# Edge attributes of a two-layer GNN in three bf16 parts, and no drain of GpSimd

### What does this kernel compute?

```python
msg_in = concat([x[dst], x[src], edge_attr])                  # 25000 x 144
messages = relu(msg_in @ W_m1 + b_m1) @ W_m2 + b_m2
aggregated = segment_sum(messages, dst)
updated = relu(concat([x, aggregated]) @ W_u1 + b_u1) @ W_u2 + b_u2
x1 = layernorm(x + layer_norm(x + updated, gamma, beta))

agg1 = segment_mean(x1[src], dst)
h = relu(x1 @ W_self1 + agg1 @ W_neigh1 + b1)
agg2 = segment_mean(h[src], dst)
out = layernorm(x1 + h @ W_self2 + agg2 @ W_neigh2 + b2)
```

### Which lines change?

Each f32 attribute is written as the sum of three bf16 numbers, each the rounded rest of the one before; the weights too. VectorE makes the parts of the attributes (`m_split`, four operations a chunk, each part twice, beside one another), and of the weights (once). Four bf16 transposes then bring a chunk's parts to the partitions, in an order in which the six pairs of the first matmul (three parts times weight parts 1 and 2) fill 128 rows, and the three pairs with weight part 3 fill 64 rows of the second. The parts are stored by tile, so both matmuls span all 512 columns. Three `drain()` calls of GpSimd and the one at the end of the program are left out; ahead of the last four scatters only the waits for the dense rows of each are kept.

```diff
-        w_m1e = sb("w_m1e", [P, TC, P])
+        w_e, w_er = sb("w_e", [P, P]), sb("w_er", [P, P])
+        w_e12, w_e2, w_e3 = sb("w_e12", [P, P], BF16), sb("w_e2", [P, P], BF16), sb("w_e3", [H, P], BF16)
+        ident_b = sb("ident_b", [P, P], BF16)
...
-        m_eaT = sb("m_eaT", [P, 2, P])
+        m_eaT = sb("m_eaT", [P, 2, EC], BF16)
...
-        block = ctx.enter_context(nc.Block())
+        block = ctx.enter_context(nc.Block(no_gpsimd_drain=True))
...
-            pool.drain()
             pool.wait_ge(rows_found, 1)
             landed(x1_stored, 32, 2)
...
-            pool.drain()
             landed(h1_stored, 32, 2)
...
             for c in range(NCH):
-                if c == NCH - 1:
-                    pool.drain()
-                elif c >= FINE:
+                if FINE <= c < NCH - 1:
                     dense_landed(c)
-                elif c % 4 == 0:
+                elif c < FINE and c % 4 == 0:
                     dense_landed(c + 3)
...
             def m_in(c):
                 pe.wait_ge(*gathered(c))
-                pe.wait_ge(ea_in[c % 3], count(c, 16, 3))
+                pe.wait_ge(m_split_sb, count(c))
...
-                tr(psE[0][:, 0:P], ea[:, c % 3], ident[:, :])
+                for t in range(TC):
+                    tr(parts_t(t), ea_parts[:, c % 3, t].rearrange("p b k f -> p (b k f)"), ident_b[:, :])
                 transposes(ps, rows, m_T_ps)
...
                 mm(ps[:, :], w_m1[:, :], m_xT[:, c % 3], start=True, stop=False, skip_group_check=True)
-                for t in range(TC):
-                    last = mm(ps[:, t * P:(t + 1) * P], w_m1e[:, t], m_eaT[:, c % 2], start=False, stop=(t == TC - 1),
-                              skip_group_check=True)
-                last.then_inc(m_hid_ps, 1)
+
+                mm(ps[:, :], w_e12[:, :], m_eaT[:, c % 2], start=False, stop=False, skip_group_check=True)
+                mm(ps[:, :], w_e3[:, :], m_eaT[0:H, c % 2], start=False, stop=True, skip_group_check=True).then_inc(m_hid_ps, 1)
...
+                after(V.tensor_copy(w_e12[:, :], w_e[:, :]))
+                after(V.tensor_tensor(w_er[:, :], w_e[:, :], w_e12[:, :], ALU.subtract))
+                after(V.tensor_copy(w_e2[:, :], w_er[:, :]))
+                V.tensor_tensor(w_e3[:, :], w_er[0:H, :], w_e2[0:H, :], ALU.subtract)
+                after(V.tensor_copy(w_e12[H:P, :], w_e2[H:P, :]))
...
+            def m_split(c):
+
+                wait(dve, m_T_ps, count(c - 3))
+                dve.wait_ge(ea_in[c % 3], count(c, 16, 3))
+                v, rows = [ea_parts[:, c % 3, :, :, n] for n in range(3)], attrs(c)
+                twice = lambda ap: ap.unsqueeze(2).to_broadcast([P, TC, 2, EF])
+                after(V.tensor_copy(v[0], twice(rows)))
+                after(V.tensor_tensor(ea_rest[:, :, :], rows, v[0][:, :, 0], ALU.subtract))
+                after(V.tensor_copy(v[1], twice(ea_rest[:, :, :])))
+                V.tensor_tensor(v[2], twice(ea_rest[:, :, :]), v[1], ALU.subtract).then_inc(m_split_sb, 1)
...
             def stage1(m):
                 c = K1 * (m - M1)
+                edge(m_split, c + 1)
                 edge(m_scan, c)
...
                 edge(n_rec2, c)
+                edge(m_split, c + 3)
                 edge(n_x1_, c)
                 edge(n_var1_, c + 1)
                 dense(f_rec2, node_step(m - 1))
+                edge(m_split, c + 2)
                 edge(n_sum, c - 1)
```

More of the change, by code:

```diff
@@ L246, in build_gnn @@
         er = sb("er", [P, RING, BANK])
-        ea = sb("ea", [P, 3, P])
+        ea = sb("ea", [P, 3, TC * EF])
+        ea_parts, ea_rest = sb("ea_parts", [P, 3, TC, 2, 4, EF], BF16), sb("ea_rest", [P, TC, EF])
         same = sb("same", [H + 1, 3, EC])
@@ L289, in build_gnn @@
         er_in, ea_in, line_in, src_in = sems("er_in", RING), sems("ea_in", 3), sems("line_in", 3), sems("src_in", 3)
-        m_T_ps, m_xT_sb, m_eaT_sb, m_hid_ps, m_hid_sb, m_agg_sb, m_u_ps = map(
-            sem, "m_T_ps m_xT_sb m_eaT_sb m_hid_ps m_hid_sb m_agg_sb m_u_ps".split())
+        m_split_sb, m_T_ps, m_xT_sb, m_eaT_sb, m_hid_ps, m_hid_sb, m_agg_sb, m_u_ps = map(
+            sem, "m_split_sb m_T_ps m_xT_sb m_eaT_sb m_hid_ps m_hid_sb m_agg_sb m_u_ps".split())
         count_stored, counts_in, counts_inv, inv_stored = (
@@ L340, in attrs @@
         def attrs(c):
-            return ea[:, c % 3, 0:TC * EF].rearrange("p (t f) -> p t f", f=EF)
+            return ea[:, c % 3].rearrange("p (t f) -> p t f", f=EF)
         raw_lines = [line.rearrange("(a q p) -> q a p", a=2, p=P)
@@ L393, in load_ea @@
             def load_ea(c):
-                wait(sp, m_T_ps, count(c - 3))
+                wait(sp, m_split_sb, count(c - 3))
                 if c == 3:
@@ L477, in _ @@
             sp.dma_start(w_m1[H:P, 0:H], W_m1[0:H, :]).then_inc(edge_w_in, 16)
-            for t in range(TC):
-                sp.dma_start(w_m1e[EF * t:EF * (t + 1), t, 0:H], W_m1[2 * H:2 * H + EF, :]).then_inc(edge_w_in, 16)
+            for lo in (0, H):
+                for n in range(3):
+                    sp.dma_start(w_e[lo + EF * n:lo + EF * (n + 1), 0:H], W_m1[2 * H:2 * H + EF, :]).then_inc(edge_w_in, 16)
             sp.dma_start(w_m2[0:H, :], W_m2).then_inc(edge_w_in, 16)
@@ L763, in edge_weights @@
             def edge_weights():
-                pe.wait_ge(edge_w_in, 16 * 9)
+                pe.wait_ge(edge_w_in, 16 * 11)
                 pe.wait_ge(early_step, E_READY)
@@ L842, in g_o, with parts_t @@
                 rows_out(bank_g(s), [(g_h[:, s % 2], bd_s2[:, :])], g_o_ps, begin=False)
+            def parts_t(t):
+                return psE[0][:, t * H:(t + 1) * H].bitcast(BF16)
             def m_in(c):
                 pe.wait_ge(*gathered(c))
-                pe.wait_ge(ea_in[c % 3], count(c, 16, 3))
+                pe.wait_ge(m_split_sb, count(c))
                 wait(pe, n_x1_sb, count(c - 3))
@@ L910, in q_h_ @@
                 if c == 0:
-                    pe.wait_ge(edge_w_in, 16 * 12)
+                    pe.wait_ge(edge_w_in, 16 * 14)
                 pe.wait_ge(q_T_sb, count(c))
@@ L1127, in m_ea @@
                 wait(act, m_hid_ps, count(c - 2))
-                copy(m_eaT[:, c % 2], psE[0][:, 0:P], m_T_ps, m_eaT_sb, c)
+                copy(m_eaT[:, c % 2], psE[0][:, 0:EC // 2].bitcast(BF16), m_T_ps, m_eaT_sb, c)
             def m_relu(c):
@@ L1305, in _ @@
             V.memset(falls_lane[:], 0.0)
-            for w in (bd_s1, w_m1, w_m1e, w_comb, w_n1, bd_c, bd_u2, bd_s2, pick, ea):
+            for w in (bd_s1, w_m1, w_e, w_comb, w_n1, bd_c, bd_u2, bd_s2, pick, ea_parts):
                 V.memset(w[:], 0.0)
@@ L1321, in _ @@
             V.tensor_tensor(bd_c[:, :], bd_c[:, :], ident[:, :], ALU.add)
+            V.tensor_copy(ident_b[:, :], ident[:, :])
             dve.wait_ge(early_step, E_T)
@@ L1382, in edge_weights @@
                 V.memset(bm1x_c[H:H + 1, :], 1.0)
-                dve.wait_ge(edge_w_in, 16 * 9)
+                dve.wait_ge(edge_w_in, 16 * 11)
                 dve.wait_ge(edge_w_ps, W_MSG)
```

### What did one profiled run look like?

One profiled execution on the slowest core, in us unless ns is written; L12 is line 12 of the kernel. 1 busy time (PEld: TensorE's weight loads), 2 busy tenths in 40 slices (PEclk: granted clock), 3 DMA queues, 4 the chain that ended last, 5 costly groups with the idle time before them and its releaser, 6 DMA issues.

```text
span 1345.3 us, 27468 instructions
## 1 busy us (share of the span) xinstructions
PE 1297.1 (96%) x9282; PEld 1085.1 (81%) x9282; DVE 1077.1 (80%) x2108; ACT 892.7 (66%) x1815; POOL 950.9 (71%) x992
## 2 busy tenths in 40 slices
PE   6899999999999999899999999999999999999994
PEld 5677777877787787699988998888888888888883
DVE  5777777777777777677787776999999998888884
ACT  3466666666666665566656666777777777777773
POOL 6777777777777770776677661777777777777774
PEclk9899999999999999899999999999999999999997
DMA  5344544444554542577777775767766632333331
GB/s 156 74 112 112 114 111 104 112 112 106 107 123 96 115 109 64 142 191 188 181 189 196 187 187 136 187 182 177 181 178 168 180 110 83 99 102 103 102 95 56
DMA packets 298677, 179.18 MB, mean 133 GB/s; under 512 B 233393, under 2 KB 237819, under 8 KB 298517
## 3 DMA queue, kind: packets, MB, share of 16 engines
q1 hardware_dynamic: 265717, 144.78, 41.0%
q0 software_dynamic: 31424, 30.95, 11.2%
q10 hardware_dynamic: 1396, 1.68, 0.4%
HBM read 120.32 MB, written 60.01 MB: 134 GB/s over the span
## 4 chain that ended last, share of the span: by engine, by line
PE 55%; POOL 28%; issue 10%; DVE 2%; DMA 2%; POOLq 1%; SPq 1%; ACT 1%; ACTq 0%; DVEq 0%
POOL er L642 15%; POOL out_rows L731 13%; PE psF L784 9%; PE psE L784 8%; PE psM L777 4%; PE psM L784 4%; PE psG L784 4%; PE psG L835 4%; PE psF L801 3%; PE psF L777 3%; PE psG L777 2%; PE psE L935 1%; PE psM L871 1%; PE psM L860 1%; PE psM L935 1%
## 5 line engine op out<-in xcount | busy, mean ns | idle before, releaser
L642 POOL DMA_INDIRECT er<-in_x,edges x376 | 362.6, 964 | 114.6 <-issue 114.3
L642 POOL DMA_INDIRECT er<-x_rows,rows x196 | 188.8, 963 | 110.8 <-issue 54.8
L642 POOL DMA_INDIRECT er<-h_rows,rows x196 | 188.3, 960 | 87.9 <-issue 58.8
L731 POOL DMA_INDIRECT out_rows<-held,edges x196 | 193.3, 986 | 69.5 <-issue 69.2
L1488 DVE TENSOR_TENSOR_SCAN psM<-same,psM 64x512 f32<-64x512 f32 x98 | 125.1, 1276 | 10.1 <-DMA inv<-inv_line 4.8
L784 PE MATMUL psM<-bd_c,held 128*128 128x128 f32 x784 | 125.0, 275 | 0.1
L784 PE MATMUL psF<-bd_u,f_U 128*128 128x128 f32 x632 | 122.4, 275 | 0.6 <-ACT f_U L1067 0.6
L784 PE MATMUL psF<-bd_c,f_xT 128*128 128x128 f32 x632 | 122.2, 275 | 0.0
L784 PEld LDWEIGHTS psM<-bd_c,held 128*128 128x128 f32 x784 | 107.1, 192 | 8.1 <-issue 4.1
L1427 DVE TENSOR_REDUCE n_var<-held 128x8 f32<-128x512 f32 x98 | 66.8, 682 | 54.4 <-ACT held L1071 54.0
L1075 ACT ACTIVATE f_std<-f_var,eps_c 128x8 f32<-128x8 f32 x196 | 58.1, 296 | 68.9 <-DVE f_var L1427 68.3
(11 more groups left out here) (241 smaller groups left out, 3626.0 us busy)
## 6 DMA issues: line engine op xcount, KB each, us to landing
xd<-in_x SPq DMA_DIRECT2D x98, 256.0 KB
out_rows<-g_out SPq DMA_DIRECT2D x98, 256.0 KB, 2.5
held<-src_line SPq DMA_DIRECT2D x49, 256.0 KB, 3.4
x_rows<-held SPq DMA_DIRECT2D x98, 128.0 KB
same<-same_line SPq DMA_DIRECT2D x98, 128.0 KB
inv<-inv_line SPq DMA_DIRECT2D x98, 128.0 KB
h_rows<-late SPq DMA_DIRECT2D x98, 128.0 KB, 2.6
same<-same_line SPq DMA_DIRECT2D x49, 130.0 KB
```

The source lines that it names most:

```text
L642: pool.indirect_dma_start(into, None, table, bass.IndirectOffsetOnAxis(index, 0)).then_inc(s, 16)
L731: pool.indirect_dma_start(out, bass.IndirectOffsetOnAxis(edges[:, SIDX, t:t + 1], 0), held[:, t * H:(t + 1) * H], None, bounds_check=bound ...
```

### How fast was the old version?

| what | value |
|---|---|
| median time | 1346.84 us |
| the profiled execution: its own time, and its span | 1347.01 us, 1345.3 us |
| TensorE, VectorE, ScalarE, GpSimd busy over the span | 96%, 80%, 66%, 71% |
| the same from 150 to 550 us (inside stage 1), of 400 us | 392.4, 302.0, 254.8, 279.0 us |
| granted clock of TensorE, whole span and 150 to 550 us | 0.99, 1.00 |
| first gather of the uninterrupted row, and start of the last gather of stage 1 | 15.44 us, 503.94 us |
| the two waits of GpSimd before stages 2 and 3 | 33.2 us, 28.4 us |
| the drain ahead of the last four scatters, in GpSimd's queue | 12.26 us, from 1323.5 us |
| VectorE's last operation (the last dense output rows) | 1332.76 to 1333.45 us |
| seven small dependent operations of VectorE for the bias rows (L1370 to L1376) | 35.33 to 37.17 us |

### What was predicted before the run?

The prediction took GpSimd's gathers to bound stage 1 and the scatters with their drain the end. Sum: 1346.8 - 4.8 (drain) - 0.9 (last two chunks) + 1 (VectorE) = 1342 us, range 1337 to 1348.

### Did it help?

The edit cost 2.0% of the run time.

The changed kernel takes 1374.58 us (median of four runs, 1371.83 to 1376.1); the kernel before took 1347.44 us beside it. The ratio is 1.0202, interval 1.0187 to 1.0217: it is 2% slower. The profiled execution has a span of 1371.7 us, 26.4 us more than before.

The account below looks back on a forecast made before the run.

Parts of the forecast that it names:

- GpSimd sets the pace of stage 1, TensorE only keeps step: Stage 1: 386 gathers follow one another without waits, 1.27 us each; TensorE looks full (392.4 of 400 us) but follows them.
- VectorE's added work was expected to fit, at a cost of 1 us: Stage 1: four small dependent operations a chunk, about 1.05 us each chunk, 51 us in all, fit beside 302 of 400 us busy.
- The 1 us: Allowance for VectorE's added work, as a cost at the start or by slower gathers: 1 us added to the forecast.
- TensorE is spared 0.1 to 0.4 us a chunk: Stage 1: attribute matmuls fall from 0.89 to about 0.43 us, four bf16 transposes replace one f32; 47 chunks' saving becomes waiting.
- The last two chunks were to give 0.9 us to the end: End of stage 1: only the two chunks behind the last gather pass TensorE's saving on, about 0.9 us with matmuls alone.
- The drain ahead of the last four scatters costs 4.8 us: Kernel end: without it two scatters go earlier, two wait for the last output rows; last starts about 1337.6 us, 4.8 us less.
- The strongest way to the other side: Stage 1: splits sit between VectorE's bank-freeing operations; 0.6 us a round over 17 rounds, 10 us more, 1352 us; slower: chance 0.16.

### Why was the prediction wrong?

The main cause: the four small VectorE operations that split a chunk's attributes stand in VectorE's order ahead of operations that TensorE waits for. With them each round of stage 1 became 1.9 us longer (29.8 to 31.7 us), 27.8 us in 15 rounds. With the first round starting 4.8 us later, that is nearly all of the 33 us between the changed kernel and the kernel before without drains (1374.58 and 1341.58 us). With the splits left out and all the rest of the change kept, the kernel took 1346.97 us with rounds of 30.0 us; with the splits added to the kernel before and its drains taken out, nothing else changed, it took 1371.89 us with rounds of 31.7 us, on the same chip.

- **"GpSimd sets the pace of stage 1, TensorE only keeps step": right for the gathers, and read too generously for TensorE.** The gathers ran without a gap, three chunks in 30.5 us (24 at 1.27 us). But TensorE had hardly any slack: from 150 to 550 us it was busy 392.4 of 400 us, and its fullest rounds took 31.4 us (71.56 to 103.00 us), longer than the gathers, made up only in rounds with less of the dense work (28.4 us from 165.73 to 194.09 us). The chain that ended last lay on TensorE from 71 to 241 us. After the change TensorE was busy 375.1 of 400 us, in a longer stage, and GpSimd waited for it 15.8 us from 150 to 500 us, against 0.3 us.
- **VectorE's added work was expected to fit, at a cost of 1 us: the step that failed.** The size of the work was right: 1.05 us a chunk were forecast from seven like operations in the kernel before, and the trace has 0.97 us busy in four operations and 2.2 us for two splits. What failed was to set it against VectorE's free quarter (302 of 400 us busy). The longest part of that idle time, 38.0 us from 150 to 500 us, lay ahead of the variances, where VectorE waited for ScalarE; the splits stood elsewhere, two of them between the reciprocal (`n_rec2`) and the product that frees TensorE's bank, one ahead of the scan whose sums TensorE multiplies next. TensorE's wait for that product rose from 1.5 to 16.0 us from 150 to 500 us, and its matmuls now waited 3.0 us for the scan. Moving them, with the same work, brought 1374.6 us down to 1350.7 us: 11.5 us for the pair, 12.4 us for the single one.
- **The start.** The 1 us was to cover this too. The mark of the first round, the 32 matmuls that stand together, came 4.8 us later (71.56 to 76.39 us). With the splits alone added it came at 73.9 us, against 71.4 us without them; the changed kernel, which has also the five operations on the weights in VectorE's prologue, reached it at 76.4 us. Why both together cost 2.5 us more than the splits alone stays open; with the weights' operations and no splits the mark came at 71.3 us, so alone they cost nothing here.
- **TensorE is spared 0.1 to 0.4 us a chunk: at the lower edge.** In the chain the attribute matmuls fell from 0.89 to 0.54 us and the transposes rose from 0.11 to 0.38 us, 0.08 us in all. The last two chunks were to give 0.9 us to the end. From TensorE's first work on the last chunk to the last mark, a stretch that holds the matmuls of both, the kernel before took 11.35 us (507.82 to 519.17 us) and the kernel with the bf16 path and no splits 11.05 us (510.42 to 521.47 us): 0.3 us, and this term was three times too large.
- **The drain ahead of the last four scatters costs 4.8 us: right.** Without the drains, and nothing else changed, the kernel took 1341.58 us beside 1347.18 us, 5.6 us less. There, and in the changed kernel, the last scatter started 4.1 us after the last dense rows were computed, in place of 9.0 us. These microseconds are inside the 1374.6 us.
- **The strongest way to the other side was named, and undersized.** It said that the splits sit between operations that free banks and that rounds would grow by 0.6 us to a time of 1352 us, inside a chance of 0.16 for slower. This mechanism came, at three times the size (1.9 us a round), but it is about half of what the order cost: the pair ahead of the bank's release is worth 11.5 us, and the split ahead of the scan, which it did not name, 12.4 us. The longest wait of TensorE for the bank was 3.1 us, against 0.8 us before; three splits of 1.1 us made a round 1.9 us longer, so some of their work was still hidden.

The Trainium skill's page "VectorE: DVE Perf Modes", section "The TRN2 errata — SBUF-src ops pay a fixed extra latency per instruction", gives (N + 151) / 0.96 ns for an f32 add of two tensors. By that, an estimate for the splits' two subtractions of 64 and 128 columns is 224 and 291 ns; the trace agrees, with 226 and 293 ns. Narrow tiles gain little: a quarter of the columns of a 512-wide operation (0.68 us here) costs 0.29 us, and a split has four dependent operations, 0.97 us in all for 64 or 128 columns each.

### What carries over to other kernels?

Work put on an engine with a quarter of its time free is free only where that engine waits; list its idle gaps in order, and look at what the neighbours wait for behind each place where the new operations go. Where two engines are nearly level, as here the gathers (30.5 us for three chunks) and TensorE's fullest rounds (31.4 us), a third engine needs only 2 us in the wrong place to become part of the path; here a change of order alone won back 24 of the 33 us. Trade VectorE work for TensorE work only after adding up both sides of TensorE's path: here four cheap transposes ate three quarters of what the cheap matmuls gave.

### What did the runs show of the hardware that was not expected?

- A drain of GpSimd ahead of scatters took 12.26 us in its queue, and the next scatter started 9.25 us after the end of the one before it; the last scatter before it had ended 7.3 us before the drain did.
- Half the work in one place cost as much as the double in another: one split ahead of the scan 12.4 us (with the pair moved), two ahead of the bank's release 11.5 us.
- Beside the kernels with the splits left out and with the splits alone added, the kernel before, unchanged, ran between 1345.5 and 1359.3 us at granted clocks of 0.985 to 0.990. Elsewhere it stayed within 1345.0 to 1350.2 us at 0.986 to 0.992. What makes this spread stays open.
